# A windowed-attention branch laid out anew beside a global one: MLP of one window beside the projections of the next

### Which function is being tuned?

```python
xn = layernorm(x)
out = x + attention(xn) + ffn(xn)
# first branch, 16 heads of 16, all 4096 keys
def yat_dense(x, w, b, alpha):
    dot = x @ w
    return (dot * dot / (sum(x * x) + sum(w * w) - 2 * dot + EPS) + b) * scale
sq = (q @ k.T) ** 2
w = softmax(sq / (|q|^2 + |k|^2 - 2 * sq + EPS))
out = (w @ v) @ wo + bo
# second branch, two such layers, 8 heads of 64
def _layer(x, wqkv, qs, ksc, wo, lg, lb, w1, b1, w2, b2):
    qkv = shift_token(x) @ wqkv               # half of the columns come from the token before
    q, k = l2norm(q) * qs, l2norm(k) * ksc
    q, k = rotary_xpos(q, k)
    o = local_attention(q, k, v)              # 128 queries look at 256 keys, q times 8
    x = x + o @ wo
    h = layernorm(shift_token(x)) * lg + lb
    a, g = split(h @ w1 + b1)                 # 2 x 682
    return x + (a * gelu(g)) @ w2 + b2
```

### Which lines change?

The second branch's steps get a table of slots. A period has 64 slots as before, but in it the window i goes through its projections and its local attention while window j = i - 1 goes through layernorm and MLP; there is one more period at the end for the last window's MLP. Bank 0 holds the projections and turns of i; bank 1 holds the norm and most of the inner layer of j, whose last two chunks of each half go to bank 0. The shift by one token before the layernorm is made by one or two matmuls with constant matrices instead of two DMAs. The inverse root of the layernorm moves from GpSimd to VectorE with fewer operations, the normalised rows from VectorE to ScalarE, and q's rotation from VectorE to GpSimd. The factor 8 goes into the rope table, the gelu is written straight to the hidden rows, b2 becomes one more row of w2, the two key blocks lie side by side so that one matmul takes 256 keys, and the weights load in three groups.

Of the new functions the new lines are shown; the old ones stand in the kernel above.

```diff
+def newton(dve, out, half, tmp, sem, base):
+
+    dve.wait_ge(sem, base)
+    dve.tensor_scalar(out.bitcast(I32), half.bitcast(I32), -0.5, float(0x5F3759DF - (1 << 22) - (1 << 30)),
+                      ALU.mult, ALU.add).then_inc(sem, 1)
+    for k in range(3):
+        at = base + 1 + 3 * k
+        dve.wait_ge(sem, at)
+        dve.tensor_tensor(tmp, out, half, ALU.mult).then_inc(sem, 1)
+        dve.wait_ge(sem, at + 1)
+        dve.tensor_tensor(tmp, tmp, out, ALU.mult).then_inc(sem, 1)
+        dve.wait_ge(sem, at + 2)
+        dve.scalar_tensor_tensor(out=out, in0=tmp, scalar=1.5, in1=out, op0=ALU.add, op1=ALU.mult).then_inc(sem, 1)
 
...
-EARLY = 2 * PER - NFC
 FULL = HID // P
-N_F_WEIGHTS = 16 * (2 * DC + 2 * DC + 4 + 2 * NFC + 6)
+REST = HID - FULL * P
+QKV_LOADS, MLP_LOADS = 16 * (DC + 6), 16 * (DC + 2 * DC + 3 + 2 * NFC)
+
+
+
+PE_X_TURN, PE_K_DOT, PE_Q_DOT, PE_V_DOT, PE_Q_TURN, PE_K_TURN = 0, 4, 6, 8, 20, 24
+PE_SIMS, PE_S_TURN, PE_PV, PE_O_TURN, PE_WO, PE_SHIFT = (28, 36), (42, 46), (50, 52), 56, 58, 62
+PE_H_TURN, PE_GATES, PE_EARLY, PE_LATE, PE_DOWN = 5, (8, 10), (12, 13), (16, 18), (21, 22)
+ACT_XT, ACT_K, ACT_Q, ACT_V, ACT_QT, ACT_KT = 1, 5, 7, 9, 21, 25
+ACT_EXPS, ACT_ST, ACT_OT, ACT_NORM, ACT_HT, ACT_GELU = ((32, 33), (40, 41)), (43, 47), 57, 3, 6, 14
+DVE_SSQ, DVE_TOPS, DVE_SUMS, DVE_SCALE, DVE_X1 = 12, (32, 40), 45, 56, 62
+DVE_STATS, DVE_GATE_EARLY, DVE_GATE_LATE, DVE_X2 = 2, 20, 21, 26
+POOL_SEAM, POOL_ROPE, POOL_NORMS, POOL_Q, POOL_K = 0, 4, (13, 14), (15, 16, 17), (18, 19, 20, 21)
+SP_LOAD, SP_QKV, SP_WO, SP_MLP, SP_STORE = 0, 14, 60, 26, 28
 
 
 def ffn_tensors(nc, ctx):
...
+def periods():
+
+    for i in range(NWIN + 1):
+        for slot in range(SLOTS):
+            yield slot, i if i < NWIN else None, i - 1 if i else None
...
-        sp.dma_start(f["hs"][1:P, :], f["x1"][b][0:P - 1, D // 2:D]).then_inc(s["shift"], 16)
-            sp.dma_start(f["hs"][0:1, :], f["x1"][nbuf][P - 1:P, D // 2:D]).then_inc(s["shift"], 16)
...
-        dve.wait_ge(s["roped"], i + 1)
-        dve.tensor_tensor(tq[:, :, 0:hf], q3[:, :, hf:FD], sinq[:, :, 0:hf], ALU.mult)
-        dve.tensor_tensor(tq[:, :, hf:FD], q3[:, :, 0:hf], sinq[:, :, hf:FD], ALU.mult).then_inc(s["q_swapped"], 1)
-        yield
-        dve.wait_ge(s["q_swapped"], i + 1)
-        dve.tensor_tensor(q3, q3, cosq, ALU.mult).then_inc(s["q_straight"], 1)
-        dve.wait_ge(s["q_straight"], i + 1)
-        dve.tensor_tensor(qk[:, 0, :], qk[:, 0, :], tmp[:, 0, :], ALU.add).then_inc(s["q_rot"], 1)
...
-        dve.wait_ge(s["ln_rstd"], RSQRT_OPS * (i + 1))
-        if i:
-            dve.wait_ge(s["h_turned"], i)
-        dve.tensor_scalar(f["hn"][:, 0:D // 2], f["x1"][b][:, 0:D // 2], f["mv"][:, 0:1], f["lr"][:, :],
-                          ALU.subtract, ALU.mult)
-        dve.tensor_scalar(f["hn"][:, D // 2:D], f["hs"][:, :], f["mv"][:, 0:1], f["lr"][:, :],
-                          ALU.subtract, ALU.mult).then_inc(s["normed"], 1)
...
-        pool.wait_ge(s["ln_var"], i + 1)
-        rsqrt_guess(pool, f["lr"][:, :], f["mv"][:, 1:2], s["ln_rstd"], RSQRT_OPS * i)
-        rsqrt_rounds(pool, f["lr"][:, :], f["mv"][:, 1:2], f["lt"][:, :], s["ln_rstd"], RSQRT_OPS * i, range(3))
...
+    def x_turn(i):
+        pe.wait_ge(s[f"x_in{i % 2}"], 32 * (i // 2 + 1))
+        if i:
+            pe.wait_ge(s["x1"], i)
+        for c in range(DC):
+            tr = pe.transpose(ps[0][:, c * P:(c + 1) * P], x[i % 2][:, c * P:(c + 1) * P], ident[:, :])
+        tr.then_inc(s["x_turned"], 1)
...
+    def k_dot(i):
         l, w = window(i)
...
+        pe.wait_ge(s["xT"], i + 1)
+        pe.wait_ge(s["seam"], i + 1)
+        if w == 0:
+            pe.wait_ge(s["w_qkv"], QKV_LOADS * (l + 1))
+        project(i, 1).then_inc(s["k_dot"], 1)
...
+    def q_dot(i):
+        pe.wait_ge(s["qk_squared"], 2 * i + 1)
+        project(i, 0).then_inc(s["q_dot"], 1)
...
+    def v_dot(i):
+        pe.wait_ge(s["qk_squared"], 2 * i + 2)
+        project(i, 2).then_inc(s["v_dot"], 1)
...
+    def q_turn(i):
+        pe.wait_ge(s["v_copied"], i + 1)
         if i:
...
+            pe.wait_ge(s["gated"], NFC * (i - 1) + NFC - PER)
+        pe.wait_ge(s["q_rot"], i + 1)
+        turn(0)
...
+    def k_turn(i):
+        pe.wait_ge(s["qk_T"], 2 * i + 1)
+        pe.wait_ge(s["k_rot"], i + 1)
+        turn(1)
...
+    def sims(i, hp):
+
+        w, b = window(i)[1], i % 2
+        cols = keys(w, b)
+        if hp == 0:
+            pe.wait_ge(s["qk_T"], 2 * i + 2)
+            if i:
+                pe.wait_ge(s["x2"], i)
+        else:
+            pe.wait_ge(s["exps"], FH * i + 4)
+        for out in ps:
+            pe.matmul(out[:, :].rearrange("p (c n) -> p c n", c=2)[:, :, cols], f["ident16"][:, :],
+                      f["mask"][:, b, cols].unsqueeze(1).broadcast_to([P, 2, cols.stop - cols.start]),
+                      start=True, stop=False, skip_group_check=True)
+        for c in range(2):
+            for e, out in enumerate(ps):
+                r = slice(e * FD, (e + 1) * FD)
+                k = kT[r, hp + c, :, :].rearrange("p u n -> p (u n)")[:, cols]
+                mm = pe.matmul(out[:, c * 2 * WINDOW + cols.start:c * 2 * WINDOW + cols.stop], qT[r, hp + c, :], k,
+                               start=False, stop=True, skip_group_check=True)
+        mm.then_inc(s["sims"], 1)
...
+    def shift(i):
+
+        w = window(i)[1]
+        pe.wait_ge(s["x1"], i + 1)
+        mm = pe.matmul(ps[1][:, 0:P], f["down1"][:, :], f["x1"][i % 2][:, P:D], start=True, stop=(w == 0))
         if w:
...
+            mm = pe.matmul(ps[1][:, 0:P], f["corner"][:, :], f["x1"][(i + 1) % 2][:, P:D], start=False, stop=True)
+        mm.then_inc(s["shifted"], 1)
...
+    def h_turn(j):
+        pe.wait_ge(s["normed"], j + 1)
+        for c in range(DC):
+            tr = pe.transpose(ps[1][:, c * P:(c + 1) * P], f["hn"][:, c * P:(c + 1) * P], ident[:, :])
+        tr.then_inc(s["h_turned"], 1)
...
+    def gates(j, half):
+
+        l, w = window(j)
+        if half == 0:
+            pe.wait_ge(s["h_T"], j + 1)
+            if w == 0:
+                pe.wait_ge(s["w_mlp"], MLP_LOADS * (l + 1))
+        for q in (2 * half, 2 * half + 1):
+            up(ps[1], q, 1, q)
...
+    def early(j, part):
+
+        if part and j + 1 < NWIN:
+            pe.wait_ge(s["v_copied"], j + 2)
+        for q in range(PER, NFC):
+            mm = up(ps[0], q - PER + 2 * (1 - part), part, q)
+        if part == 0:
+            mm.then_inc(s["gates"], 1)
...
+    def late(j, half):
+        if half == 0:
+            pe.wait_ge(s["gelu"], NFC * j + PER)
+        for q in (2 * half, 2 * half + 1):
+            mm = up(ps[1], q, 0, q)
+        if half:
+            mm.then_inc(s["late"], 1)
...
+    def down(j, half):
+
+        if half == 0:
+            pe.wait_ge(s["gated"], NFC * (j + 1))
+        for c in range(half * NFC // 2, (half + 1) * NFC // 2):
+            rows = FC[c][1] + (c == NFC - 1)
+            mm = pe.matmul(ps[1][:, 0:D], f["hh"][0:rows, c, :], f["w2"][0:rows, c, :],
+                           start=(c == 0), stop=(c == NFC - 1))
+        if half:
+            mm.then_inc(s["down"], 1)
...
+    def norm(j):
+        act.wait_ge(s["ln_mean"], j + 1)
+        if j:
+            act.wait_ge(s["h_turned"], j)
+        act.activation(f["hn"][:, 0:P], f["x1"][j % 2][:, 0:P], ACT.Identity, bias=f["lm"][:, :], scale=f["lr"][:, :])
+        act.activation(f["hn"][:, P:D], ps[1][:, 0:P], ACT.Identity, bias=f["lm"][:, :],
+                       scale=f["lr"][:, :]).then_inc(s["normed"], 1)
...
+    def gelu(j):
+        act.wait_ge(s["gates"], j + 1)
+        if j:
+            act.wait_ge(s["down"], j)
         for q, (c0, mc) in enumerate(FC):
...
+            src = ps[1][0:mc, q * P:(q + 1) * P] if q < PER else ps[0][0:mc, (q - PER) * P:(q - PER + 1) * P]
+            act.activation(f["hh"][0:mc, q, :], src, ACT.Gelu, bias=f["b1"][0:mc, 1, q:q + 1]).then_inc(s["gelu"], 1)
...
+    def squares(i):
+
         dve.wait_ge(s["qk_squared"], 2 * i + 2)
+        if i:
+            dve.wait_ge(s["rinv"], RSQRT_OPS * i)
         dve.tensor_reduce(f["ssq"][:, :], tmp[:, :, :].rearrange("p j (h d) -> p (j h) d", d=FD),
                           AX.X, ALU.add).then_inc(s["sq_sums"], 1)
...
+        dve.wait_ge(s["sq_sums"], 2 * i + 1)
+        dve.tensor_scalar(f["ssq"][:, :], f["ssq"][:, :], 1e-24, None, ALU.max).then_inc(s["sq_sums"], 1)
...
+    def first_sum(i):
         dve.wait_ge(s["proj"], i + 1)
...
+        dve.wait_ge(s[f"x_in{i % 2}"], 32 * (i // 2 + 1))
         if i:
...
+            dve.wait_ge(s["shifted"], i)
+            dve.wait_ge(s["x2"], i - 1)
+            dve.wait_ge(s["normed"], i - 1)
+        dve.tensor_tensor(f["x1"][i % 2][:, :], ps[0][:, 0:D], f["x"][i % 2][:, :], ALU.add).then_inc(s["x1"], 1)
...
+    def stats(j):
+        dve.wait_ge(s["shifted"], j + 1)
+        if j:
+            dve.wait_ge(s["normed"], j)
```

(111 more changed lines are left out.)

603 lines of the change are left out of this document (267 added, 336 removed).

### What does the profiler show before the change?

The page is one execution under the profiler, slowest core; times in us unless marked ns, Lnnn a source line. Parts: engine busy times, 40 slices in busy tenths (PEclk is TensorE's granted clock), DMA queues, the critical chain, the costliest instruction groups (busy, mean ns, idle before and its releaser), DMA issues.

```text
span 9236.8 us, 192003 instructions
## 1 busy us (share of the span) xinstructions
PE 7790.1 (84%) x71268; PEld 5079.6 (55%) x71268; DVE 7814.6 (85%) x12487; ACT 5996.0 (65%) x12536; POOL 7422.0 (80%) x6520
## 2 busy tenths in 40 slices
PE   5588888888888888888878888888888888888887
PEld 3255555555555555555555555555555555555555
DVE  7588888888888888888878888888888888888886
ACT  3366666666666666666656666666666666666665
POOL 4488888888888888888878888888888888888885
PEclk7699999999999999999999999999999999999999
DMA  3500000000000000000010000000000000000002
GB/s 92 160 12 7 15 5 15 7 7 14 7 15 6 15 7 5 15 7 15 6 33 7 5 15 7 13 7 8 13 7 15 5 15 8 7 14 7 8 5 79
DMA packets 321352, 164.93 MB, mean 18 GB/s; under 512 B 221582, under 2 KB 315300, under 8 KB 318372
## 3 DMA queue, kind: packets, MB, share of 16 engines
q1 hardware_dynamic: 320420, 152.65, 6.0%
HBM read 85.48 MB, written 62.91 MB: 16 GB/s over the span
## 4 chain that ended last, share of the span: by engine, by line
PE 55%; POOL 16%; ACT 14%; issue 7%; DMA 3%; DVE 3%; SPq 1%; ACTq 0%; POOLq 0%; DVEq 0%
PE rotating_ps L626 16%; PE rotating_ps L630 7%; PE out_ps L641 7%; PE rotating_ps L612 6%; ACT weights_T L690 4%; PE second_ps L977 4%; POOL pair L810 4%; ACT f_sim L1151 3%; DMA f_h_shift<-f_x 3%; POOL weights L806 3%; PE second_ps L1065 3%; PE second_ps L989 3%; ACT weights L678 2%; PE second_ps L1104 2%; POOL quad L812 2%
## 5 line engine op out<-in xcount | busy, mean ns | idle before, releaser
L690 ACT ACTIVATE weights_T<-rotating_ps 128x512 f32<-128x512 f32 x4096 | 2468.4, 603 | 2790.3 <-PE rotating_ps L630 2759.4
L678 ACT ACTIVATE weights<-rotating_ps,score_unit 128x512 f32<-128x512 f32 x4096 | 2841.6, 694 | 43.5 <-PE rotating_ps L612 43.5
L806 POOL TENSOR_SCALAR weights<-weights 128x2048 f32<-128x2048 f32 x1024 | 1972.5, 1926 | 1010.8 <-ACT weights L678 523.4
L626 PE MATMUL rotating_ps<-ident,weights 128*128 128x128 f32 x16384 | 2665.8, 287 | 128.1 <-ACT weights_T L690 106.5
L810 POOL TENSOR_TENSOR pair<-weights 128x1024 f32<-128x1024 f32 x1024 | 2443.8, 2387 | 85.4
L626 PEld LDWEIGHTS rotating_ps<-ident,weights 128*128 128x128 f32 x16384 | 1937.3, 146 | 790.2 <-ACT weights_T L690 289.1
L725 DVE RECIPROCAL inverse_ps<-oct 128x256 f32<-128x256 f32 x1024 | 1801.7, 1759 | 151.4 <-POOL oct L816 66.3
L752 DVE CUSTOM_DVE_ANT_1 weights<-weights,inverse_ps,row_top 128x1024 f32<-128x1024 f32 x1536 | 1900.3, 1237 | 16.2 <-issue 0.3
L612 PE MATMUL rotating_ps<-k_stack,q_stack 128*128 128x512 bf16 x4096 | 1604.2, 392 | 27.2 <-DMA q_stack<-scratch_qstack 24.3
L630 PE MATMUL rotating_ps<-top_row,minus_ones 128*128 128x512 bf16 x4096 | 1593.4, 389 | 0.0
L742 DVE TENSOR_TENSOR inverse_ps<-inverse_ps,pair 128x512 f32<-128x512 f32 x2048 | 1425.4, 696 | 121.6 <-DVE row_top L752 3.3
(11 more groups left out here) (203 smaller groups left out, 8110.9 us busy)
## 6 DMA issues: line engine op xcount, KB each, us to landing
scratch_qstack<-part SPq DMA_DIRECT2D x128, 128.0 KB
scratch_kstack<-part SPq DMA_DIRECT2D x128, 128.0 KB
k_stack<-scratch_kstack SPq DMA_DIRECT2D x16, 1024.0 KB, 5.3
q_stack<-scratch_qstack SPq DMA_DIRECT2D x512, 32.0 KB, 1.8
scratch_values<-values SPq DMA_DIRECT2D x16, 512.0 KB, 7.4
head_values<-scratch_values SPq DMA_DIRECT2D x16, 512.0 KB, 6.3
f_rope_in<-in_rope SPq DMA_DIRECT2D x64, 128.0 KB, 2.2
x_tiles<-in_x SPq DMA_DIRECT2D x8, 512.0 KB, 7.5
```

Source lines behind the costliest of these rows:

```text
L626: pe.matmul(out[:, j * P:(j + 1) * P], w[n % NW][:, c * P:(c + 1) * P], const["ident"][:, :], start=(j == 0), stop=False, is_transpose=Tru ...
L678: act.activation(w[n % NW][:, j * G:(j + 1) * G], bank(("S", 8 * n + j))[:, :], ACT.Square, scale=keep["unit"][:, tile, h:h + 1]).then_inc ...
L690: act.activation(pt[m % NPT][:, :], bank(("T", m))[:, :], ACT.Exp).then_inc(s["emptied"], 1)
L806: pool.tensor_scalar(d, d, -1.5 * SHRINK, POLE * SHRINK, ALU.mult, ALU.add).then_inc(s["denoms"], 1)
```

### What were the times without the change?

| what | before |
|---|---|
| median of 3 runs | 9253.29 us |
| the profiled execution's own time | 9238.5 us |
| its span | 9236.8 us |
| PE busy | 7790.1 us, 84% |
| weight loads (PEld) | 5079.6 us, 55% |
| DVE busy | 7814.6 us, 85% |
| ACT busy | 5996.0 us, 65% |
| POOL busy | 7422.0 us, 80% |
| instructions | 192003 |
| chain that ended last | PE 55%, POOL 16%, ACT 14%, issue 7%, DMA 3%, DVE 3% |

### What was predicted before the run?

The prediction took TensorE as the limit, 120 us busy of 135 per window. Stalls falling from 14 us to 10 save 256 us and the 65th period costs 15: 9253 - 256 + 15 = about 9010 us, range 8800 to 9200.

### Did it help?

Change in run time: -4.2%.

The kernel after takes 8873.49 us (median of 4 runs, 8858.57 to 8875.0) against 9258.57 us for the kernel before in the same set. The ratio is 0.9581, with a 95% interval of 0.956 to 0.9602: 385 us less.

What follows compares the result with a forecast made beforehand.

Steps and rivals of the forecast that it cites:

- TensorE is the limit and its stalls set the period: TensorE, 120 us busy of 135 per window, is the limit; its stalls fall from 14 us to 10, saving 256 us.
- Most of the k stall stays: TensorE's idling for k's rotation, 6.4 us a window, is mostly kept, since q's rotation now precedes k's on GpSimd.
- The wait for gelu stays, about 2 us: The up matmuls' wait for gelu in the second branch, about 2 us a window, stays.
- The root costs VectorE 2 to 3 us: The layernorm's root adds a dozen tiny VectorE operations, priced at GpSimd's 0.19 us each, about 2 to 3 us.
- The 65th period gives back about 15 us: The added last period, whose end runs beside no attention, costs about 15 us.
- The shift by DMA: Making the token shift by matmul removes VectorE's wait for the DMA, 2.8 us.

### Why was the prediction right, and where its sum was not?

**The main cause of the measured outcome.** The kernel became 385 us faster mainly because TensorE no longer stands for GpSimd's rotation of k, and because VectorE, late behind it, was relieved in the same stroke. The wait for k was 6.5 us a window (340.5 us in 52) and is 0.15 us now (7.9 us from 1000 to 8000 us). With that wait alone taken out of the kernel before, the kernel took 9041.34 us, 240 us less, and not the 397 us that 62 windows of 6.4 us come to, because TensorE then waited 6.2 us a window for VectorE's row maximum instead of 1.8. With 3.9 us of q's rotation cut from VectorE as well it took 8868.5 us, 173 us less again, and with VectorE's sum of squares moved behind the squares 8760.67 us, another 108 us. The reverse holds too: in the kernel after, starting GpSimd's rotations four slots later brought back 4.9 us of wait a period and cost 281 us. Against these gains stands one loss, the layernorm's root on VectorE, which took 269 us back (below).

**"TensorE is the limit and its stalls set the period": right for the sum, with parts that did not hold.** The forecast was that stalls would go from 14 to 10 us a window. They went from 18.5 to 13.2 us by the groups of all its lines. The size of the difference was nearly right, partly by luck, since two errors of its parts offset each other. And TensorE is not the limit alone: on the chain that ended last it had 55% in the kernel before, and in the kernel after VectorE has 32%, TensorE 24% and GpSimd 17%.

**"Most of the k stall stays": wrong.** The forecast gave the k turn 10 us more room by moving it from 6 to 11 slots behind the norms (the inverse roots for q and k on GpSimd), and 10 us more work on GpSimd in front of it, 4 for q and 6 for one more group of products. GpSimd's part was sized about right: from the start of the norms to the end of k's rotation it took 16.9 us before (3044.06 to 3060.92) and 25.9 us after. TensorE's was not, because slots are not equally long. In the kernel before it stood at the k turn 10.7 us after the norms began and waited 6.3 us:

```profile
3044.06 0.21 POOL L64 TENSOR_SCALAR f_rinv<-f_ssq 128x16 int32<-128x16 int32 x1
...
3061.06 1.09 PE L1021 MATMUL second_ps<-ident,f_shared 128*128 128x128 f32 x4 [6.30 <-POOL f_shared L1335]
```

In the kernel after the norms start at 2956.03 and the turn at 2982.12. TensorE's matmuls of the second branch in between, and its long wait:

```profile
2956.01 1.25 PE L1153 MATMUL second_ps<-f_hT,f_w 128*128 128x128 f32 x8
2964.24 0.61 PE L631 MATMUL rotating_ps<-k_stack,q_stack 128*128 128x512 bf16 x1 [3.66 <-ACT weights_T L711]
2964.64 1.92 PE L1153 MATMUL second_ps<-f_hT,f_w 128*128 128x128 f32 x8
2969.47 1.05 PE L1153 MATMUL second_ps<-f_hT,f_w 128*128 128x128 f32 x8
2972.83 0.60 PE L1058 MATMUL second_ps<-ident,f_shared 128*128 128x128 f32 x4
2975.05 1.54 PE L1190 MATMUL second_ps<-f_w,f_hidden 128*128 128x256 f32 x6
2977.29 1.65 PE L1190 MATMUL second_ps<-f_w,f_hidden 128*128 128x256 f32 x6
2982.12 0.63 PE L1058 MATMUL second_ps<-ident,f_shared 128*128 128x128 f32 x4 [0.56 <-POOL f_shared L1544]
```

The other window's up and down matmuls, 7.4 us of work, now lie between the norms and the turn, where the kernel before had none, and so does a stall of 3.7 us for ScalarE. So TensorE reaches the turn after 25.5 us instead of 10.7, and k's rotation, which ends after 25.9 us, is just ready. Overlapping two windows gave the slow engine time by giving the fast one work; a part of that time is another stall.

**"The wait for gelu stays, about 2 us": right that it stays, low in size.** It left the up matmuls, where it was 2.1 us a window, and came back at the first branch's scores, where it is 3.66 us in each of six periods. ScalarE, in order, loads a table, makes the six gelus and loads the table back before it empties the bank that TensorE needs:

```profile
2959.36 1.28 ACT L1313 ACT_TABLE_LOAD   x1
2960.65 1.63 ACT L1313 ACTIVATE f_hidden<-second_ps,f_b 128x128 f32<-128x128 f32 x6
2962.30 1.28 ACT L711 ACT_TABLE_LOAD   x1
```

Gone, and not in the forecast, are the wait of the score matmuls for the exponentials (1.8 us a window) and that for VectorE's row maximum (1.8); the turn of the scores waits 1.0 us a period instead of 1.8.

**"The root costs VectorE 2 to 3 us": far too low.** With its neighbours it costs 6.9 us a period, 6.3 of them in nine steps on one column. The estimate took GpSimd's 0.19 us a step, and VectorE's shortest is 0.16. VectorE's and GpSimd's timelines of the kernel after (start us, us) explain the rest. VectorE's:

```profile
2926.40 1.73 DVE L92 TENSOR_TENSOR f_ln_tmp<-f_ln_rstd,f_ln_mv 128x1 f32<-128x1 f32 x1
2928.16 0.16 DVE L94 TENSOR_TENSOR f_ln_tmp<-f_ln_tmp,f_ln_rstd 128x1 f32<-128x1 f32 x1
2928.36 2.21 DVE L96 SCALAR_TENSOR_TENSOR f_ln_rstd<-f_ln_tmp,f_ln_rstd 128x1 f32<-128x1 f32 x1
2930.61 0.16 DVE L92 TENSOR_TENSOR f_ln_tmp<-f_ln_rstd,f_ln_mv 128x1 f32<-128x1 f32 x1
2930.80 1.11 DVE L94 TENSOR_TENSOR f_ln_tmp<-f_ln_tmp,f_ln_rstd 128x1 f32<-128x1 f32 x1
```

GpSimd's, same moment:

```profile
2926.22 1.90 POOL L831 TENSOR_SCALAR weights<-weights 128x2048 f32<-128x2048 f32 x1
2928.20 2.35 POOL L835 TENSOR_TENSOR pair<-weights 128x1024 f32<-128x1024 f32 x1
2930.63 1.26 POOL L837 TENSOR_TENSOR quad<-pair 128x512 f32<-128x512 f32 x1
```

Each long step ends when GpSimd's instruction ends: 2928.13 against 2928.12, 2930.57 against 2930.55, 2931.91 against 2931.89. The Trainium skill, page "SBUF — State Buffer", section "SBUF: two separate sides", says that a VectorE operation with two SBUF inputs and a GpSimd instruction that reads SBUF lock a shared port pair for a whole instruction, and the later one blocks. The trace agrees with that rule: the GpSimd instructions above read SBUF, and each long step started behind the start of one of them, while the two short ones started just ahead (2928.16 before 2928.20, 2930.61 before 2930.63). The experiment shows that the hold hangs on the operands: with one of the two inputs in PSUM the same nine steps took 1.4 us a period and the kernel 8604.27 us, 269 us less than the kernel after.

The root is on ScalarE's path too. ScalarE, in order, stood 5.6 us a period for the mean, and TensorE stood behind it for 3.75 to 4.39 us; with the gelu's 3.66 that is most of its 8.7 us for a free bank. With the root in PSUM this stall was 1.66 to 1.72 us, 2.5 us shorter, while the period became about 4 us shorter. The clock carries a part of the difference: in the kernel after the mean granted clock was 0.50 to 0.72 of full speed over the 6 us behind this stall, and with the root in PSUM 1.00 in five of six periods. At the lower level sixteen of the L660 matmuls took 1.08 us instead of 0.65. Over 1000 to 8000 us the three largest fully recorded groups of TensorE (L645, L649, L660) went from 88.1 to 86.5 us a period. So without the hold on these nine steps the change would have gained about 650 us: the kernel with the root in PSUM is 677 us below the kernel before of its own set.

**"The 65th period gives back about 15 us": about 8.** In the kernel after VectorE's last sum of the second branch starts at 8791.3 us, 8.4 us behind the last head of the first branch (8782.9); in the kernel before it lay ahead of it (9155.6 against 9170.8).

**The shift by DMA** counted for little beside the others: with the k wait out, taking its wait out too gave 11 us, within the noise of the two runs. Its worth in the presence of the k wait stays open, as does the split of the remaining gain among the projections' new order, the single 256-key matmuls, the weight loads in three groups and the smaller waits that went away.

So the forecast of 9010 us was on the right side, inside its range and 137 us too high. Two terms were mis-sized in opposite directions. The 6.4 us of stall for k that it mostly kept went away. The root was charged 4 us a period too little on VectorE, with a stall of some 4 us on TensorE behind it that the forecast did not have, and the gelu's stall grew by 1.5 us.

### What carries over to other kernels?

When engines work in order, count the time between two slots by the work that lies between them on the waiting engine; interleaving a second stream there can remove a stall without making anything faster. A wait that is removed may hide the next engine's lateness: here the k wait, 397 us in all, was worth 240 alone and more only when VectorE was relieved as well, so look for the second wait in the same place. Tiny VectorE steps with two SBUF inputs beside a busy GpSimd are priced by GpSimd's instructions and not by their own size; one operand in PSUM freed them here. And look where a removed wait went before calling it gone: the gelu's stood at another line, of another branch.

### What did the runs show of the hardware?

- A VectorE step on 128 x 1 elements with both inputs in SBUF takes 0.16 us or up to 2.2 us, until GpSimd's running instruction ends. With one input in PSUM all 54 such steps of six periods took 0.155 to 0.165 us. One-input steps on one column were never long: L1405 and L87, the two ahead of the nine, took 0.153 to 0.156 us in all 64 periods of the kernel after.
- In one and the same kernel, the step left with two SBUF inputs took 1.9 to 2.3 us directly behind nine that took 0.16 us.
- It is likely that the same hold was at work in the kernel before (not tested there): q's add, both inputs in SBUF, took 2.27 us on VectorE in the kernel before and 1.27 us on GpSimd, where the change moved it (1269 ns a piece). In one window of the kernel before it ended 0.5 us behind GpSimd's instruction (3053.98 against 3053.44).
- TensorE's granted clock fell behind its long stalls. Over the 6 us behind a stall of 6.3 to 6.9 us (for k, in the kernel before) it was 0.52 to 0.74 of full speed in five windows; behind stalls of 3.66 to 4.39 us in the kernel after 0.50 to 0.75 in twelve; and with the root in PSUM 1.00 in five of six behind stalls of 1.66 to 1.72 us, but 0.72 to 0.74 in all six behind stalls of 3.66.
- A switch of ScalarE to gelu and back took two table loads of 1.28 us each, around 1.63 us of six gelus.
